# A post-norm ViT block with a product-key expert layer: first tile embedded alone, norms moved to ScalarE, four more expert groups summed on TensorE

**Trace summary.** One profiled execution on the slowest core, in us unless ns is written; L12 is line 12 of the kernel. 1 busy time (PEld: TensorE's weight loads), 2 busy tenths in 40 slices (PEclk: granted clock), 3 DMA queues, 4 the chain that ended last, 5 costly groups with the idle time before them and its releaser, 6 DMA issues.

```text
span 300.7 us, 4504 instructions
## 1 busy us (share of the span) xinstructions
PE 248.7 (83%) x1384; PEld 184.2 (61%) x1384; DVE 236.8 (79%) x1024; ACT 102.0 (34%) x240; POOL 188.1 (63%) x183
## 2 busy tenths in 40 slices
PE   5599999989989999989557997985997689196990
PEld 4498979767565555658556684764674465064670
DVE  0114798999998979999999999399994856599792
ACT  1021224468364546865557303110214101111100
POOL 2000077777777777467887787777777877793020
PEclk9989999999999999999555999999899599879898
DMA  6990068999999999959976987999999999999001
GB/s 177 282 411 33 0 144 172 180 178 196 190 186 194 185 189 195 199 141 274 193 174 185 362 198 168 226 279 224 253 259 277 208 219 235 246 198 251 23 0 70
DMA packets 20166, 58.43 MB, mean 194 GB/s; under 512 B 3504, under 2 KB 6192, under 8 KB 20144
## 3 DMA queue, kind: packets, MB, share of 16 engines
q0 software_dynamic: 12800, 41.95, 64.3%
q1 hardware_dynamic: 7344, 16.21, 15.9%
HBM read 57.10 MB, written 1.05 MB: 193 GB/s over the span
## 4 chain that ended last, share of the span: by engine, by line
DVE 40%; DMA 19%; POOL 17%; PE 11%; issue 8%; SPq 2%; ACT 1%; POOLq 0%; DVEq 0%; ACTq 0%
POOL rows L322 15%; DMA rows<-in_table,row_index 14%; DVE rows L1130 10%; DVE row_sum L1151 6%; DVE top_idx L1049 3%; DVE top_val L1043 3%; PE keys_bank L498 3%; DVE weighted_x L1183 3%; DMA pairs_low<-in_table_pairs 3%; DVE onehot_y L1177 2%; PE mixed_bank L407 2%; PE side_bank L528 2%; DMA xT<-in_x_t 2%; DVE S L1193 1%; POOL small L329 1%
## 5 line engine op out<-in xcount | busy, mean ns | idle before, releaser
L322 POOL DMA_INDIRECT rows<-in_table,row_index x160 | 176.6, 1104 | 59.0 <-issue 37.7
L1130 DVE CUSTOM_DVE_ANT_0 rows<-rows,h 128x256 f32<-128x256 f32 x160 | 56.7, 419 | 22.6 <-DMA rows<-in_table,row_index 22.5
L1151 DVE SCALAR_TENSOR_TENSOR row_sum<-rows,weight,row_sum 128x256 f32<-128x256 f32 x90 | 36.6, 477 | 0.0
L851 ACT ACTIVATE silu_S<-keys_bank 128x384 f32<-128x384 f32 x32 | 15.5, 491 | 61.1 <-PE keys_bank L498 43.6
L498 PE MATMUL keys_bank<-h1T,pairs_high 128*128 128x384 f32 x72 | 27.6, 526 | 7.3 <-ACT silu_S L851 7.3
L498 PE MATMUL keys_bank<-h1T,pairs_low 128*128 128x384 f32 x56 | 22.5, 552 | 7.3 <-ACT silu_S L851 4.7
L828 ACT ACTIVATE diag<-consts,weight 128x128 f32<-128x128 f32 x64 | 23.4, 397 | 9.4 <-DVE weight L1137 5.8
L498 PEld LDWEIGHTS keys_bank<-h1T,pairs_high 128*128 128x128 f32 x72 | 14.6, 206 | 16.8 <-issue 10.0
L329 POOL TENSOR_TENSOR small<-small,minus_half 128x1 f32<-128x1 f32 x8 | 4.6, 578 | 28.2 <-DVE small L1023 28.1
L498 PEld LDWEIGHTS keys_bank<-h1T,pairs_low 128*128 128x128 f32 x56 | 12.0, 219 | 15.9 <-issue 7.4
L407 PE MATMUL mixed_bank<-xT,tokwT 128*128 128x256 f32 x72 | 18.0, 396 | 4.0 <-DMA xT<-in_x_t 3.3
(11 more groups left out here) (139 smaller groups left out, 495.1 us busy)
## 6 DMA issues: line engine op xcount, KB each, us to landing
pairs_high<-in_table_pairs SPq DMA_DIRECT2D x9, 512.0 KB, 9.4
pairs_low<-in_table_pairs SPq DMA_DIRECT2D x7, 512.0 KB, 7.7
rows<-in_table,row_index POOLq DMA_INDIRECT x160, 6.2
xT<-in_x_t SPq DMA_DIRECT2D x6, 384.0 KB, 6.9
out_h<-h SPq DMA_DIRECT2D x8, 128.0 KB, 1.8
tokwT<-in_tok_wT SPq DMA_DIRECT2D x6, 128.0 KB, 2.5
xT<-in_x_t SPq DMA_DIRECT2D x6, 128.0 KB, 2.7
attnwT<-in_attn_wT SPq DMA_DIRECT2D x2, 256.0 KB, 5.2
```

Of the source, the lines that this page charges most:

```text
L322: pool.indirect_dma_start(out=rows[:, i % SLOTS, :], out_offset=None, in_=table, in_offset=bass.IndirectOffsetOnAxis(ap=row_index[:, g, h ...
L851: act.activation(silu_S[:, c % SILU_RING, :], dots_bank[c % 2][:, 0:WIDTH], ACT.Silu).then_inc(silu_S_ready, 1)
L1130: last = dve.tensor_tensor_reduce(down, down, h1[:, t, :], 1.0, 0.0, ALU.mult, ALU.add, dots[:, n % 2, j:j + 1])
L1151: dve.scalar_tensor_tensor(row_sum[:, j % 2, :], row(n, j)[:, D:2 * D], weight[:, n % 2, j:j + 1], before, ALU.mult, ALU.add).then_inc(add ...
```

**Starting point.**

- time, median of 3 runs: 303.02 us (301.34 to 307.32)
- the profiled execution: time, span: 302.8 us, 300.7 us
- TensorE matmul busy: 248.7 us (83%)
- VectorE busy: 236.8 us (79%)
- GpSimd busy: 188.1 us (63%)
- ScalarE busy: 102.0 us (34%)
- mean granted clock of TensorE: 0.921
- chain that ended last, by engine: VectorE 40%, DMA 19%, GpSimd 17%, TensorE 11%, issue 8%

**Task.**

```python
h = tok(x) @ W.T + b + pos_emb                     # 768 features -> 256
kv = h @ attn_W.T; K, V = kv[..., :256], kv[..., 256:]
attended = h + softmax(h @ K.T + causal) @ V
h = layernorm(h + attended)
q = (h @ w_queries.T).reshape(b, t, 2, 4, 32)
sim = einsum('btphn,hkpn->pbthk', q, keys)         # 2 x 4 heads x 128 keys
sx, ix = top_k(sim[0], 8); sy, iy = top_k(sim[1], 8)
scores, pos = top_k(sx[..., :, None] + sy[..., None, :], 8)   # 8 of the 64 sums
indices = take_along_axis(ix[..., :, None] * 128 + iy[..., None, :], pos)
ew = silu(einsum(h, down_embed[indices])) * softmax(scores)
experts = einsum(ew, up_embed[indices])
mlp = silu(h @ w_gate.T) * (h @ w_up.T) @ w_down.T
out = layernorm(h + mlp + experts)
```

**Change tried.** Five things change.

1. The tokens are embedded in five pieces (128, 128, 256, 256, 256 tokens) in place of four of 256. The first piece of x, the position bias and the constants are loaded by DMAs issued on ScalarE; the token weights come in two DMAs in place of six.
2. First norm: VectorE makes mean and variance only, and ScalarE does the rest, with `Ln` and `Exp` in place of GpSimd's power. Final norm: GpSimd keeps the power, now behind all gathers, and ScalarE applies it.
3. Twelve groups of rows in place of eight are summed on TensorE, so tile 4's too; there are 30 row slots.
4. Tile 0's search is split into three parts (head 0, head 1, heads 2 and 3) in place of two, and the similarities alternate between the two halves of the rows.
5. The orders of the steps in all lists are other ones.

```diff
-BY_PE = 2 * HEADS
+BY_PE = 3 * HEADS
-SLOTS = 29
+SLOTS = 30
-PARTS = 2
+PARTS = [range(0, 1), range(1, 2), range(2, 4)]
+PIECES = [(0, P), (P, 2 * P), (2 * P, 4 * P), (4 * P, 6 * P), (6 * P, 8 * P)]
...
         @block.sync
-            for k in range(FK):
-                sp.dma_start(tokwT[:, k, :], tok_wT[k]).then_inc(in_w[k], 16)
-                sp.dma_start(xT[:, 0, k, :], x_t[0, :, k, :]).then_inc(in_x[0][k], 16)
-                if k == 3:
-                    sp.dma_start(posb[:, :, :], pos_bias).then_inc(in_posb, 16)
             for i in range(2):
-                sp.dma_start(attnwT[:, i, :, :], attn_wT[i]).then_inc(in_attnw[i], 16)
-            sp.dma_start(consts[:, :], constants).then_inc(in_const, 16)
-            for q in range(1, 4):
+                half = slice(i * FK // 2, (i + 1) * FK // 2)
+                sp.dma_start(tokwT[:, half, :], tok_wT[:, half, :]).then_inc(in_w[i], 16)
+            sp.dma_start(attnwT[:, 0, :, :], attn_wT[0]).then_inc(in_attnw[0], 16)
+            sp.dma_start(attnwT[:, 1, :, :], attn_wT[1]).then_inc(in_attnw[1], 16)
+            for p in range(1, len(PIECES)):
                 for i in range(2):
-                    cols = slice(i * FK // 2, (i + 1) * FK // 2)
-                    sp.dma_start(xT[:, q, cols, :], x_t[q, :, cols, :]).then_inc(in_x[q][i], 16)
+                    span = x_span(p, i)
+                    sp.dma_start(xT[:, span], x_t[:, span]).then_inc(in_x[p][i], 16)
...
         @block.gpsimd
-            def first_rstd(t):
-                pool.wait_ge(var_ready, t + 1)
-                pool.tensor_tensor(stat(t, RSTD), stat(t, VAR_EPS), minus_half[:, :], ALU.pow).then_inc(rstd_ready, 1)
...
         @block.tensor
             def similarities(t):
-                for g in range(2):
-                    for s in range(2):
+                for s in range(2):
+                    for g in range(2):
...
             embed(0, 5)
             embed(1, 0)
+            embed(1, 1)
+            embed(1, 2)
+            embed(1, 3)
+            embed(1, 4)
+            embed(1, 5)
             keys_of(0)
             keys_of(1)
...
         @block.scalar
+            def act_step(ins):
+                act_steps[0] += 1
+                ins.then_inc(acted, 1)
+                act.wait_ge(acted, act_steps[0])
+
+            def normalise(t, y, ready):
+                act_step(act.activation(stat(t, VAR_EPS), stat(t, NEG_MEAN), ACT.Copy, scale=stat(t, RSTD)))
+                act.activation(h1[:, t, :], y, ACT.Identity, bias=stat(t, VAR_EPS), scale=stat(t, RSTD)
+                               ).then_inc(ready, 1)
+
+            def first_norm(t):
+                act.wait_ge(var_ready, t + 1)
+                act.activation(stat(t, NEG_MEAN), stat(t, MEAN), ACT.Copy, scale=-1.0)
+                act_step(act.activation(stat(t, VAR_EPS), stat(t, VAR), ACT.Ln, bias=eps[:, :]))
+                act_step(act.activation(stat(t, RSTD), stat(t, VAR_EPS), ACT.Exp, scale=-0.5))
+                normalise(t, y_bank[:, 0:D], h1_ready)
+
+            def final_norm(n):
+                t = FINISH[n]
+                act.wait_ge(var2_ready, n + 1)
+                act_step(act.activation(stat(t, NEG_MEAN), stat(t, MEAN), ACT.Copy, scale=-1.0))
+                act.wait_ge(rstd2_ready, n + 1)
+                normalise(t, h1[:, t, :], result_ready)
+
+            def load_x():
+                for i in range(2):
+                    act.dma_start(xT[:, x_span(0, i)], x_t[:, x_span(0, i)]).then_inc(in_x[0][i], 16)
+                act.dma_start(posb[:, :, :], pos_bias).then_inc(in_posb, 16)
+                act.dma_start(consts[:, :], constants).then_inc(in_const, 16)
...
         @block.vector
             def first_statistics(t):
                 step(dve.bn_stats(stat(t, STATS, 6), y_bank[:, 0:D]))
-                step(dve.bn_aggr(stat(t, MEAN, 2), stat(t, STATS, 6)))
-                dve.tensor_scalar(stat(t, VAR_EPS), stat(t, VAR), EPS, None, ALU.add).then_inc(var_ready, 1)
-
-            def first_norm(t):
-                dve.wait_ge(rstd_ready, t + 1)
-                dve.tensor_scalar(h1[:, t, :], y_bank[:, 0:D], stat(t, MEAN), stat(t, RSTD),
-                                  ALU.subtract, ALU.mult).then_inc(h1_ready, 1)
+                dve.bn_aggr(stat(t, MEAN, 2), stat(t, STATS, 6)).then_inc(var_ready, 1)
```

More of the change, by code:

```diff
@@ L233, in vit_block_kernel, with x_span, x_part @@
         dve_step = sem("dve_step")
+        def x_span(p, i):
+            first, end = PIECES[p]
+            half = FK // 2 * (end - first)
+            return slice(FK * first + i * half, FK * first + (i + 1) * half)
+        def x_part(p, k):
+            first, end = PIECES[p]
+            return xT[:, FK * first + k * (end - first):FK * first + (k + 1) * (end - first)]
         block = ctx.enter_context(nc.Block())
@@ L313, in gathers @@
                     g, h = divmod(n, HEADS)
-                    if j == 0 and g == 0 and h % (HEADS // PARTS) == 0:
-                        pool.wait_ge(index_ready, h // (HEADS // PARTS) + 1)
+                    if j == 0 and g == 0 and h in [part[0] for part in PARTS]:
+                        pool.wait_ge(index_ready, [part[0] for part in PARTS].index(h) + 1)
                     elif j == 0 and g > 0 and h == 0:
-                        pool.wait_ge(index_ready, PARTS + g)
+                        pool.wait_ge(index_ready, len(PARTS) + g)
                     if SLOTS <= i < TOPK * BY_PE + SLOTS:
@@ L391, in _ @@
             gathers(152, 156)
+            gathers(156, 160)
+            final_rstd(0)
+            final_rstd(1)
             final_rstd(2)
             final_rstd(3)
-            gathers(156, 160)
             final_rstd(4)
@@ L400, in _, with embed @@
         def _(pe):
[L401 to L405, removed]
+            def embed(p, k):
+                pe.wait_ge(in_w[k // (FK // 2)], 16)
+                pe.wait_ge(in_x[p][k // (FK // 2)], 16)
+                if p >= 3 and k == 0:
+                    pe.wait_ge(h0T_ready, p - 1)
+                width = PIECES[p][1] - PIECES[p][0]
                 for o in range(DK):
-                    last = pe.matmul(embed_bank[q][:, o * QUARTER:(o + 1) * QUARTER], tokwT[:, k, o * P:(o + 1) * P],
-                                     xT[:, q, k, :], start=(k == 0 and o == 0), stop=(k == FK - 1),
+                    last = pe.matmul(embed_bank[p][:, o * width:(o + 1) * width], tokwT[:, k, o * P:(o + 1) * P],
+                                     x_part(p, k), start=(k == 0 and o == 0), stop=(k == FK - 1),
                                      skip_group_check=True)
@@ L532, in add_mlp @@
                 pe.wait_ge(m_ready, MK * (1 + t // (TILES // 2)))
[L533 to L540, removed]
+                if t == 6:
+                    pe.wait_ge(var2_ready, FINISH.index(5) + 1)
+                elif t == 7:
+                    pe.wait_ge(added, 2)
                 elif t == FIRST + 1:
                     pe.wait_ge(var2_ready, FINISH.index(4) + 1)
-                elif t == LAST - 1:
-                    pe.wait_ge(var2_ready, FINISH.index(0) + 1)
+                elif t not in GATHER:
+                    pe.wait_ge(gates_ready, 4 * STEPS)
                 opens = t in BY_DVE or t not in GATHER
@@ L595, in _ @@
             embed(1, 0)
+            embed(1, 1)
[3 more added lines that the diff above has]
+            embed(1, 5)
             keys_of(0)
             keys_of(1)
+            values_of(0)
             scores(0)
-            values_of(0)
             scores(1)
-            embed(1, 1)
+            values_of(1)
+            embed(2, 0)
             turn_probs(0)
-            values_of(1)
+            turn_probs(1)
+            embed(2, 1)
             attend(0)
[L605 to L608, removed]
+            embed(2, 2)
+            embed(2, 3)
+            embed(2, 4)
             turn_h1(0)
-            embed(1, 5)
+            embed(2, 5)
             query(0)
@@ L616, in _ @@
             keys_of(3)
+            turn_h1(1)
+            embed(3, 0)
             values_of(3)
@@ L644, in _ @@
             embed(3, 5)
+            attend(2)
+            turn_probs(3)
+            similarities(1)
+            values_of(4)
+            keys_of(4)
+            embed(4, 0)
+            turn_h1(2)
+            keys_of(5)
+            scores(4)
+            attend(3)
+            scores(5)
+            embed(4, 1)
+            embed(4, 2)
+            embed(4, 3)
+            embed(4, 4)
+            embed(4, 5)
             turn_h1(3)
@@ L653, in _ @@
             scores(7)
+            values_of(6)
             turn_h1(4)
+            attend(5)
             query(4)
-            attend(5)
             similarities(4)
-            values_of(6)
+            query(2)
+            values_of(7)
             turn_probs(6)
@@ L661, in _ @@
             turn_h1(5)
[L662 to L663 removed]
             similarities(2)
             attend(6)
+            hidden_gate(0)
+            query(3)
```

(190 more changed lines are left out.)

265 lines of the change are left out of this document (108 added, 157 removed).

**Forecast.** The prediction took the gather stream (some 214 us, starting late) and VectorE to hold the end. 303 us less 5 (start), 8 (VectorE) and 3 (GpSimd), plus 3 (TensorE), gave 290 us, with 8 chances in 10 for 280 to 300 us.

**Effect.** Run time went up by 4.6%.

The changed kernel took 314.75 us (median of 4 runs, 314.32 to 318.71) beside 304.14 us for the kernel before (4 runs, 301.34 to 307.32): a ratio of 1.0457, 95% interval 1.0388 to 1.0526. Ratios with an interval are taken over the fast runs alone, since some executions of a kernel are slower at a lower granted clock, and so they are not exactly the quotients of the medians beside them (here 1.035). The changed kernel is slower by about 4.6%, or 3.5% by the medians. The profiled execution has a span of 313.1 us.

A forecast was written before the change was run, and what follows sets the result against it.

The forecast's parts named there:

- the strongest way to the other side: First norms' logarithm: two ScalarE function loads of 1.28 us per norm, 20.5 us over eight, about 310 us; slower by over 2%: 0.08.
- the sum: Whole kernel: 303 us less 5 (start), 8 (VectorE) and 3 (GpSimd), plus 3 (TensorE), giving 290 us.
- The start was to bring the first gather forward by 5 us: Opening: fewer issues ahead of x, less data and a first search over one head bring the first gather about 5 us forward.
- The 12.3 us of waiting for indices: Gather stream: besides starting only once tile 0 had indices, it lost another 12.3 us waiting for indices.
- VectorE was to lose 17 us, half of it counted: VectorE: 32 row sums go (13 us), eight norms (4.3 us) and smaller steps; 8 us counted, as gathers then limit.
- ScalarE was to pay 12 us for 32 diagonals: ScalarE, late stretch: 32 diagonals of 0.37 us, 12 us, on an engine only 6.5 of 40 us busy.
- TensorE was charged 3 us for the four more groups: TensorE, late stretch: 32 more matmuls on an engine nearly full (33.7 of 40 us), charged 3 us.
- The powers off GpSimd were to free 3 us: GpSimd: powers no longer standing between gathers free 3 us.
- The terms of VectorE, GpSimd and TensorE: In the sum: VectorE gains 8 us, GpSimd gains 3 us, TensorE costs 3 us.

**Why the prediction was wrong.**

The kernel was forecast at 290 us in a range of 280 to 300 us, with 0.76 for faster. It took 314.75 us beside 304.14 us.

**The main cause is the 16 function loads of ScalarE in the first norms.** The changed kernel makes the norm's factor as exp(-0.5 ln(var)). The trace has a load of 1.283 us ahead of each of the 8 logarithms and another ahead of each of the 8 exponentials, 20.5 us, and those two lines, loads and the short operations behind them, have 3.3% each of the chain that ended last, about 20.7 of 313.1 us. With Identity and Copy in their place and nothing else altered, the kernel's ratio to the one before fell from 1.0457 (1.0399 when measured again) to 0.9757. The ratios with and without the loads come from different groups of runs. Within one group, on one chip, the same norm put alone into the old kernel took 334.89 us with logarithm and exponential and 311.4 us without, where the old kernel took 312.46 us.

Step by step:

- *The loads were named as the strongest way to the other side, priced at 20.5 us and 310 us, and left out of the sum.* The price was right, and the sum was wrong by it; no reason was given for counting it as nothing. The trace before already showed 1.28 us for each load of ScalarE, and that exponential and silu made it load 14 times in a run. That a logarithm standing between an attention's exponential and its own would bring a load each way should have been the likeliest case, not a remote one. The Trainium skill, "ScalarE: Activation LUTs", section "Table sets: the hidden batching unit", says that logarithm then exponential need one load, as one named set holds both. By that rule the norms would bring at most one load each and, with the attention's exponentials in the same set, few. The trace has two per norm, so here the rule didn't hold, and the measurement decides. What the Trainium skill says in the same section of Copy and Identity, that every set holds them, the runs bear out: with these two in the norm no load stood in it in either order of the lists.
- *Why the loads could not hide on an engine that was 34% busy.* They stand in a serial chain: all tiles share the bank of the attended sum, so the product of the next tile waits for the norm, the turn and the copy of this one. From statistics to normed tile, tile 0 took 2.12 us before, 5.00 us with the loads and 2.30 us without. The last tile's turned values were copied at 94.7 us before, at 119.2 us in the changed kernel and at 102.5 us in the one without loads. Where the change's norm alone was put into the old kernel, 17 more loads (21.8 us) cost 23.5 us: nothing hid. In the changed kernel, 16 loads (20.5 us) put the last tile's copy back by 16.7 us, so there a part was absorbed on the way.
- *The start was to bring the first gather forward by 5 us.* The mechanism was right: x is there at 4.95 us where the chain stood on it until 14.5 us, and without loads the first gather starts at 31.3 us where it had been 37.6, 6.3 us earlier. With the loads it starts at 34.9 us. But the last gather starts at 274.3 us (272.4 before), as the indices and slots of the later tiles came late. The 12.3 us of waiting for indices that were called a further loss hold 6.97 us ahead of the first gather, which is this same late start.
- *VectorE was to lose 17 us, half of it counted.* It lost 17.1 us. But the late stretch from 170 to 210 us, where both had been busy for over 33 of 40 us, became TensorE's: it is busy for all 40 us, and VectorE for 28.1.
- *ScalarE was to pay 12 us for 32 diagonals.* This step held: they took 12.4 us.
- *TensorE was charged 3 us for the four more groups.* This term was too small. The profile before gave 28.9 us for eight groups (14.5 and 14.4), so 14.4 us for four; by the page TensorE's busy time rose 13.7 us in the changed kernel (this includes the other cut of the embedding), and putting the four groups back on VectorE in the version without loads took off 9.4 us. What the move does to the time is not resolved: the ratio to the old kernel was 0.9757 with twelve groups on TensorE and 0.9834 with eight, with overlapping intervals (0.9676 to 0.9837 and 0.9647 to 1.0022).
- *The powers off GpSimd were to free 3 us.* GpSimd's idle time ahead of gathers rose instead from 59.0 to 105.9 us. Of that, 25.8 us are only booked elsewhere (the idle time right before the first gather is 32.76 us now and was 6.97 us, behind the first powers); the rest is more than covered by the wait for slots behind TensorE's sums, 34.0 us in place of 4.2. The nearest run is the old kernel with the new first norm and no loads: its eight powers off GpSimd and its eight norms off VectorE together brought 0.39% (0 to 0.78%), some 1.2 us.

The sum had a gain of 13 us; without the loads it was 7.4 us (2.43% of 304.14, by the interval 5.0 to 9.9 us). So the step that failed first is the loads left out of the sum, about 20 us. About 6 us are then still missing, and two traces of one chip show where they are not: against the old kernel with the same load-free norm, the changed kernel without loads issues its first gather 6.4 us earlier (31.3 against 37.7 us) and its last 9.9 us earlier (263.7 against 273.6 us), and is 7.6 us faster (303.83 against 311.4 us). The start came in full, then, and by itself nearly makes up the gain. The terms of VectorE, GpSimd and TensorE, 8 us together in the sum, gave little. The mis-sized price of the groups on TensorE is the likely reason; as the run with eight groups does not resolve it, this part stays open.

**What to carry to other kernels.**

Before a function goes to ScalarE, write down the sequence of functions in its list: each one that the current set lacks costs a load, 1.28 us in these traces, and one that stands between two calls of another set costs it twice, whatever the operation's size. A logarithm and exponential for 128 numbers took 0.50 us of work and 2.56 us of loading. A load counts in full or nearly so where the step is in a serial chain, here through one shared bank, however idle the engine is on average: 17 more loads of 21.8 us cost 23.5 us here. And when work moves from one nearly full engine to another, take the price on the receiving engine from its own row, and look at the stretch, not at the mean.

**What the runs showed of the hardware.**

- ScalarE's load took 1283 ns, in all kernels, 10 to 31 times a run, and the operation behind it began at once (load from 21.33 us for 1.28, logarithm at 22.62 us). A single exponential beside the attention's kept its set: only 2 of 8 norms reloaded, and that kernel took 306.14 us against 303.83 us, in overlapping ranges.
- The pair of logarithm and exponential loaded twice in each of the 8 norms, in both orders of the lists, 16 loads each time.
- The same kernel before took 304.14, 312.46 and 306.15 us (medians) in three groups of runs. The first two ranges don't overlap (301.34 to 307.32, 309.91 to 314.19). That is a spread of 2.7%, more than several of the effects here.
- Letting the similarities alternate between the two row halves did not shorten them. The eight matmul records of one tile took 1.14 us in the kernel before (from 29.06 us) and 1.13 us in the changed one (from 44.16 us). That all 64 were busy for 9.9 us in place of 9.1 comes from one tile, whose eight took 1.95 us from 158.69 us on, where the granted clock was 0.77 (158 to 163 us).

```profile
L487 PE MATMUL sims<-keysB,qs 64*128 64x256 f32 x64 | 9.9, 430 | 0.6 <-ACT qs L798 0.6
```

This row of the changed kernel's groups by line gives a mean of 430 ns for one, where it was 402 ns: a mean that hides that only one tile differs.
